# Three parts of an accumulated matmul, moved to later slots of TensorE's schedule in a selective-scan stage

### What does this kernel compute?

```python
def _mamba(seq, in_proj_w, conv1d_w, conv1d_b, x_proj_w, dt_proj_w, dt_proj_b, A_log, D, out_proj_w):
    xz = jnp.einsum('nld,ed->nle', seq, in_proj_w)
    xi, z = jnp.split(xz, 2, axis=-1)
    xc = jax.lax.conv_general_dilated(xi.transpose(0, 2, 1), conv1d_w, (1,), ((D_CONV - 1, 0),), ...,
                                      feature_group_count=D_INNER)
    xc = jax.nn.silu((xc + conv1d_b[None, :, None]).transpose(0, 2, 1))
    xdbl = jnp.einsum('nld,ed->nle', xc, x_proj_w)
    dt, Bm, Cm = jnp.split(xdbl, [DT_RANK, DT_RANK + D_STATE], axis=-1)
    dt = jax.nn.softplus(jnp.einsum('nlr,dr->nld', dt, dt_proj_w) + dt_proj_b)
    A = -jnp.exp(A_log)
    dA = jnp.exp(dt[..., None] * A)
    dBx = dt[..., None] * Bm[:, :, None, :] * xc[..., None]

    def step(h, inp):
        a, b, c = inp
        h = a * h + b
        return (h, jnp.sum(h * c[:, None, :], axis=-1))
    h0 = jnp.zeros((seq.shape[0], D_INNER, D_STATE), dA.dtype)
    _, ys = jax.lax.scan(step, h0, (dA.transpose(1, 0, 2, 3), dBx.transpose(1, 0, 2, 3), Cm.transpose(1, 0, 2)))
    ym = ys.transpose(1, 0, 2) + D * xc
    ym = ym * jax.nn.silu(z)
    return jnp.einsum('nld,ed->nle', ym, out_proj_w)
```

### What does the change do?

In each chunk's 32 slots the three parts of the even convolution for two chunks ahead are issued in slots 27, 29 and 30 in place of slots 25, 26 and 28. Slot 27 also holds an `add`, which stands ahead of the convolution part in program order. Nothing else changes.

```diff
                     if s == 24 and before_end(n, 2):
                         turn(n + 2)
-                    if s in (25, 26, 28) and before_end(n, 2):
-                        conv_even(n + 2, (25, 26, 28).index(s))
+                    if s in (27, 29, 30) and before_end(n, 2):
+                        conv_even(n + 2, (27, 29, 30).index(s))
```

### What did one profiled run look like?

One profiled execution on the slowest core, in us unless ns is written; L12 is line 12 of the kernel. 1 busy time (PEld: TensorE's weight loads), 2 busy tenths in 40 slices (PEclk: granted clock), 3 DMA queues, 4 the chain that ended last, 5 costly groups with the idle time before them and its releaser, 6 DMA issues. The chain is left out here.

```text
span 10648.6 us, 196346 instructions
## 1 busy us (share of the span) xinstructions
PE 8596.3 (81%) x61658; PEld 3647.3 (34%) x61658; DVE 8923.8 (84%) x10968; ACT 6268.9 (59%) x11797; POOL 6010.0 (56%) x3646
## 2 busy tenths in 40 slices
PE   6999999989999997787877777877877777777760
PEld 3555555555555553222222222222222222222210
DVE  7777777777777775999999999999999999999984
ACT  5666666666666664555555555555555555555543
POOL 3222222222222221878878878787778878778760
PEclk9999999999999998888888888898888888888875
DMA  2223322232332321111111111111111111111129
GB/s 67 68 68 75 73 68 68 72 78 74 74 75 73 76 73 39 37 33 37 37 33 37 37 33 38 36 33 39 34 33 39 35 33 41 33 35 39 33 49 266
DMA packets 855791, 591.00 MB, mean 56 GB/s; under 512 B 621424, under 2 KB 725872, under 8 KB 848464
## 3 DMA queue, kind: packets, MB, share of 16 engines
q1 hardware_dynamic: 751440, 423.61, 17.3%
q0 software_dynamic: 49152, 100.76, 2.6%
q10 hardware_dynamic: 54016, 51.91, 1.6%
HBM read 109.27 MB, written 103.81 MB: 20 GB/s over the span
## 5 line engine op out<-in xcount | busy, mean ns | idle before, releaser
L1190 POOL TENSOR_TENSOR b_hh<-b_hh,b_cn 128x1024 f32<-128x1024 f32 x1600 | 3834.4, 2414 | 1053.3 <-DVE b_hh L1445 1052.9
L1445 DVE TENSOR_TENSOR_SCAN b_hh<-b_dA,b_ub 128x512 f32<-128x512 f32 x3200 | 3865.7, 1208 | 0.0
L1314 ACT ACTIVATE b_dA<-b_db,b_negA 128x448 f32<-128x448 f32 x3200 | 1980.6, 634 | 1761.4 <-PE b_db L1539 1755.4
L278 POOL DMA_DIRECT2D kvsel<-kv x1536 | 1104.2, 721 | 2877.1 <-issue 2456.0
L1437 DVE TENSOR_TENSOR b_ub<-b_ub,b_bn 128x512 f32<-128x512 f32 x3200 | 2174.8, 680 | 378.2 <-PE b_ub L1539 358.3
L1539 PE MATMUL b_ub<-b_rows,b_pick 96*64 96x512 bf16 x6400 | 1405.1, 440 | 1008.2 <-DVE b_hh L1445 949.8
L1539 PEld LDWEIGHTS b_ub<-b_rows,b_pick 96*64 96x64 bf16 x6400 | 359.1, 110 | 3194.7 <-DVE b_hh L1445 2535.5
L1539 PE MATMUL b_db<-b_rows,b_pick 96*64 96x512 bf16 x6400 | 1267.2, 419 | 218.7 <-ACT b_dA L1314 214.7
L554 DVE SCALAR_TENSOR_TENSOR oacc<-vpad,vec,oacc 128x1064 f32<-128x1064 f32 (+1 forms) x934 | 1199.4, 1301 | 11.4
L1575 PE MATMUL b_acc<-b_hh,b_gather 64*32 64x512 f32 x12800 | 1050.7, 719 | 2.8 <-POOL b_hh L1190 2.8
L395 ACT ACTIVATE prob<-score,nmax 128x256 f32<-128x256 f32 (+1 forms) x1600 | 737.4, 479 | 161.0 <-issue 91.3
(11 more groups left out here) (185 smaller groups left out, 12247.5 us busy)
## 6 DMA issues: line engine op xcount, KB each, us to landing
b_rows<-b_term SPq DMA_DIRECT2D x2400, 64.0 KB, 2.0
kvsel<-kv SPq DMA_DIRECT2D x1600, 64.0 KB, 2.1
kvsel<-kv POOLq DMA_DIRECT2D x1536, 64.0 KB
xpad<-in_x SPq DMA_DIRECT2D x18, 1568.0 KB, 10.7
ys<-ysb ACTq DMA_DIRECT2D x16, 1600.0 KB, 9.4
b_yc<-ys SPq DMA_DIRECT2D x100, 256.0 KB, 2.7
xr<-b_xo SPq DMA_DIRECT2D x100, 256.0 KB, 2.7
x<-x3pad SPq DMA_DIRECT2D x16, 1568.0 KB, 18.2
```

The costliest lines, as they stand in the source:

```text
L278: eng.dma_start(kvsel[:, slot, j, :, WPIX * t:WPIX * (t + 1)].unsqueeze(1), kv[:, bass.ds(at[t], 1), :, :]).then_inc((s_kv, s_kg)[j][slot] ...
L1190: nc.gpsimd.tensor_tensor(out=now, in0=now, in1=cn[:, par, :].unsqueeze(1).broadcast_to([C, 2, HT]), op=ALU.mult).then_inc(s_pm, 1)
L1314: nc.scalar.activation(later(dA[:, k % DEEP, :]), later(db[k % 2][:, :]), ACT.Exp, scale=negA[:, 8 * q + e:8 * q + e + 1]).then_inc(s_a, 1)
L1445: nc.vector.tensor_tensor_scan(hh[:, k // 2 % PDEEP, HT * (k % 2):HT * (k % 2 + 1)], dA[:, k % DEEP, :], ub[(UNITS * par + k) % 3][:, :], ...
```

### What were the times without the change?

| | |
|---|---|
| median of 3 runs | 10605.33 us (10599.95 to 10654.83) |
| the profiled execution | 10650.4 us, span 10648.6 us |
| mean granted TensorE clock | 0.898 |
| busy, share of the span | PE 81%, DVE 84%, ACT 59%, POOL 56% |

### Did it help?

Change in run time: -0.63%.

The changed kernel took 10552.77 us (median of 5 runs, 10529.66 to 10565.96) against 10615.68 us before (5 runs, 10599.95 to 10654.83). The ratio is 0.9937, 95% interval 0.992 to 0.9953: faster by 0.63%.

The account below looks back on a forecast made before the run. The prediction took VectorE to set the pace. It added 30 us for the collision in slot 27, let +60 us of new clock falls and -60 us of kept clock cancel, and forecast 10635 us, range 10540 to 10745 us.

Parts of the forecast that it names:

- VectorE sets the pace, and only its waits for TensorE's broadcast can change: Where the change acts, VectorE's scans and multiplications set the pace; only its idle time, about 3.8 us a chunk, can change.
- At full clock the convolution's first part on top of the sum of gathers in slot 27 costs about 0.3 us: Slot 27: the two leave TensorE 1.1 us behind against 0.8 us of lead; VectorE loses 30 us over 100 chunks.
- New falls of the clock ahead of slot 27 cost 60 us: Slots 25 and 26 become light; the clock falls in one chunk in four more, about 2.5 us each, +60 us.
- The kept clock saves 60 us: Slots 29 and 30 fill up, keeping the clock for the next chunk's odd convolution; about 0.6 us per fall, -60 us.
- The prediction's named way to the other side: Fuller slots 29 to 31 keep full clock through slots 0 to 2 in most chunks: 10540 us; over 0.5% faster, chance 0.24.

### Why was the prediction wrong?

**The main cause.** The change is faster because TensorE is kept busy in the last slots of a chunk and so keeps its full clock for the odd convolution and the gates, the matmuls of slots 0 to 2 of the next chunk. Before, slots 29 and 30 held nothing but broadcasts (TensorE 38% and 42% busy at the crossing from the first into the second of the three copies of a chunk that the loop's body holds), and the granted clock fell from 1.00 to 0.50, from 2.4 to 1.2 GHz, in slot 30, 31 or 0. After, the two slots are 75% and 79% busy, and in the second and third copy slots 0 to 6 have no low clock in any of 64 chunks and take 12.30 us, against 13.76 and 12.61 us before. Over all copies slots 0 to 6 gained 0.82 us a chunk, more than the 0.77 us by which the whole chunk became shorter.

Three runs bear out the cause. Matmuls with zeros as weights added in slots 29 and 30, the convolution where it was, brought the same 12.30 us in both copies; that kernel took 10523 us, but its gain in the total came from other slots, as the first copy's slots 0 to 6 rose from 17.02 to 18.97 us. Taking out two of the three parts and leaving the end of the chunk light left slots 0 to 6 of these two copies at 13.86 and 14.16 us, and the kernel was slower than before, 10641 against 10617 us. With the convolution's last two parts both in slot 28 and nothing added in slots 29 and 30 the clock was kept as well (12.30 us in both copies, 10515 us in all): TensorE was late there and still 95% busy in slot 29. What the kernels that kept the clock in these two copies share is that TensorE had more than broadcasts to do in at least one of the two slots.

**VectorE sets the pace, and only its waits for TensorE's broadcast can change: right.** The busy time of the scan and of the multiplication stayed (3865.7 and 3867.8 us, 2174.8 and 2172.1 us), and the idle time ahead of the multiplication fell from 378.2 to 319.0 us.

**At full clock the convolution's first part on top of the sum of gathers in slot 27 costs about 0.3 us (30 us in all): about right.** In the 69 of 96 chunks that were at full clock there, slots 24 to 28 took 8.91 us before; after, such chunks (52) took 9.11 us, 0.2 us more, or 19 us over 96 chunks.

**New falls of the clock ahead of slot 27 cost 60 us: the step that failed most.** The prediction expected slots 25 and 26, emptied by the move, to bring the clock down in one chunk in four more, at 2.5 us each. The falls came: in 21 of 96 chunks the clock fell anew in slot 26 or 27. The price was wrong. 16 of these chunks took 10.09 us for slots 24 to 28 and 5 took 11.14 us, against 9.11 us at full clock, 1.2 us each on average and 26 us in all. And the sum left out what the move saves where the clock was low in any case. Such chunks lost 3.06 us each before (27 chunks, 11.97 against 8.91 us) and 2.29 us after (23 chunks, 11.40 against 9.11 us), which gives back 30 us. The prediction had estimated 2.9 and 2.5 us for just this and did not carry the difference into the sum. So both terms for the middle of the chunk, forecast at 90 us (30 and 60), came to 16 us: slots 24 to 28 lost 0.16 us a chunk.

**The kept clock saves 60 us: right in kind, too small.** The 0.6 us a chunk were the first wait in the row of VectorE that follows the fall, and the prediction stopped at it; slots 0 to 5 did give 0.53 us. A late odd convolution also makes ScalarE late (it waited 1.98 us for it, 0.51 us after the change), and ten microseconds on, in slot 6, VectorE waits a second time: 0.95 us, 0.23 us after. The mean of slot 6 fell from 2.59 to 2.31 us, 0.28 us of the 0.82, and this the sum left out. So -60 us should have been -82 us, and with the middle at +16 us the sum comes to a gain of 66 us, near the 63 us between the medians. The prediction's named way to the other side, with the clock kept through slots 0 to 2 in most chunks, is what happened; it had given a gain of over 0.5% a chance of 0.24.

The copy right behind the loop's branch has the low clock in slots 0 to 6 in 31 of its 32 turns after the change too. TensorE stands still there ahead of slot 0's broadcast, 2.3 us on average before and 2.8 us after, and slots 0 to 6 of this copy still take 16.34 us.

**The other explanation, refuted.** One could think that the change gains because it takes work out of slots 25 and 26, where TensorE was late. It is not so. With the first part alone put back in slot 25, and the other two left in slots 29 and 30, the kernel took 10437.3 us, 1.7% under the kernel before; slots 24 to 28 fell to 8.94 us. Moving the first part is the change's own loss: 0.99 us a chunk in these slots, 0.17 us of it from the pile in slot 27 and the rest from the low clock in slots 26 to 28.

**Left open.** Why the low clock in the middle of a chunk lasts into slots 26 to 28 in 27 of 96 chunks before, and in none with the zeros added or with the first part in slot 25, is not settled. In each of these kernels it begins in slot 21, 22 or 23, behind slots of broadcasts alone. All 27 long ones began in slot 22; in the two kernels that had none, it began in slot 21 or 23 in every chunk. What sets that slot was not tested. The low clock there costs 0.86 us a chunk before (9.77 us on average against 8.91 at full clock) and 0.82 us in the changed kernel, which is the larger part of the 1.35 us a chunk that the kernel with the first part in slot 25 is faster than the changed one.

The Trainium skill's page "TensorE: Matmul & The Clock Gate" tells, in the section "HAM oscillation — how this bites in real kernels", of a matmul kernel whose clock falls while TensorE stands idle for a DMA, and of the bursts behind it that run at half clock. The slow burst is seen here too, the odd convolution at 2.60 us and not 1.77. The long idle time is not: no gap of TensorE ahead of the fall was over 1.06 us in the crossing shown, and none over 1.18 us ahead of any of the 65 falls in slots 30 and 31, so here short idle times, one in each slot, were enough.

### What carries over to other kernels?

Where TensorE is not the bottleneck but works in small bursts between another engine's steps, look at the granted clock just behind each light stretch, and at what large matmul stands there: movable work can be worth more in the light stretch ahead of it than where it stands. Look also at what the work leaves behind: the slots that it left became light here, and the clock fell there anew in 21 of 96 chunks. When you price a fallen clock, follow the late result through the other engines to the next wait of the bottleneck engine, and add that wait as well; the first one was only a part here. And count a saving in the chunks that are slow already, not only the loss in those that become slow.

### What did the runs show of the hardware?

Work taken away can cost time through the clock: with 2.0 us a chunk less of matmul the kernel took 10641 us against 10617, at a mean granted clock of 0.880, against 0.898 before, 0.921 with zeros added and 0.923 in the fastest kernel.

Two fp32 matmuls with a matrix of zeros as weights kept the full clock as well as real ones did (half clock in 0% of slots 31 and 0 in both copies).

With the two matmuls added TensorE stood still for 2.5 us on average ahead of the odd convolution in the copy behind the loop's branch (31 of 32 turns), with nothing in the profile that it waited for. The changed kernel, with the same number of instructions in the loop as before, shows no such gap. Whether it is the loop's length was not tested; work added to a long loop body may cost more than its own time.
